# Backward loops of a delta-rule scan with TensorE in 64x64 tiles and half 0 half a step behind half 1, and nineteen expert tiles in place of twenty

### Which function is being tuned?

```python
def step(S, inp):
    qt, kt, vt, at, gft = inp
    bs1 = jnp.einsum('bhk,bhkv->bhv', kt, S)
    S1 = S + at[..., :, None] * bs1[..., None, :]
    S2 = jnp.exp(gft)[..., None] * S1
    bs2 = jnp.einsum('bhk,bhkv->bhv', kt, S2)
    S3 = S2 + at[..., :, None] * bs2[..., None, :] + kt[..., :, None] * vt[..., None, :]
    o = jnp.einsum('bhk,bhkv->bhv', qt, S3)
    return (S3, o)
...
out3 = jnp.stack([z, z, o], axis=2).reshape(B, 3 * N, H, HD)
out = out3[:, -N:]
...
scores = jax.nn.sigmoid(logits) * mask
masked_inputs = scores.T[:, :, None] * x[None, :, :]
gate_up = jnp.einsum('eth,ehf->etf', masked_inputs, gate_up_proj)
gate, up = jnp.split(gate_up, 2, axis=-1)
expert_out = jnp.einsum('etf,efh->eth', up * jax.nn.silu(gate), down_proj)
shared = jax.nn.silu(x @ w_gate.T) * (x @ w_up.T) @ w_down.T
out = shared + expert_out.sum(axis=0)
```

### What was edited?

Four things are changed. The three matmuls of the backward loops are each cut into two of 64x64, on quadrants of the array: the two sums use the diagonal quadrants, the identity matmul the other two, so its output halves are swapped and the stores of that sum swap them back. The identity matmul of the step before now stands between the two sums. Half 0 runs half a step behind half 1 in the orders of VectorE, TensorE, ScalarE and GpSimd. The tiles for rows with attention are counted singly: 19, the last pair having one tile only.

```diff
-            for i in range(NT):
-                for h in (1, 0):
-                    sums(h, i)
-                if i:
-                    for h in (1, 0):
-                        add_sum(h, i - 1)
-                else:
+            for i in range(NT):
+                if i:
+                    sums(0, i - 1)
+                sums(1, i)
+                if not i:
                     head_sum(1)
-                front(i)
+                front(uses(i))
+            sums(0, NT - 1)
...
+            QUADS = [slice(0, SUB), slice(SUB, P)]
+
             def sums(h, i):
...
-                T.matmul(bank[2 * h + 1], c["block"], work[:, h, 1], start=True, stop=True).then_inc(s_usum[h], 1)
-                T.matmul(bank[2 * h], c["minus"], work[:, h, 0], start=True, stop=True).then_inc(s_red[h], 1)
+                for r in QUADS:
+                    ins = T.matmul(bank[2 * h + 1][r], c["block"][r, r], work[r, h, 1], start=True, stop=True,
+                                   tile_position=(r.start, r.start))
+                ins.then_inc(s_usum[h], 1)
+                if i:
+                    add_sum(h, i - 1)
+                for r in QUADS:
+                    ins = T.matmul(bank[2 * h][r], c["minus"][r, r], work[r, h, 0], start=True, stop=True,
+                                   tile_position=(r.start, r.start))
+                ins.then_inc(s_red[h], 1)
...
-                T.matmul(bank[4 + h], c["ident"], vterm[:, h], start=i in (0, L1), stop=i + 1 in (L1, NT)
-                         ).then_inc(s_ba[h], 1)
+                for r in QUADS:
+                    to = P - SUB - r.start
+                    ins = T.matmul(bank[4 + h][to:to + SUB], c["ident"][r, r], vterm[r, h], start=i in (0, L1),
+                                   stop=i + 1 in (L1, NT), tile_position=(r.start, to))
+                ins.then_inc(s_ba[h], 1)
...
+            u_term(1, 0)
+            y_term(1, 0)
             step(0, 0)
+            c_keys(1)
             for i in range(1, NT + 1):
-                u_term(1, i - 1)
-                y_term(1, i - 1)
+                move_on(1, i)
+                if i not in (L1, NT):
+                    step(1, i)
                 u_term(0, i - 1)
-                if i == 1:
-                    c_keys(1)
-                move_on(1, i)
                 y_term(0, i - 1)
                 if i == L1:
+                    step(1, i)
                     move_on(0, i)
                 if i < NT:
-                    step(1, i)
+                    u_term(1, i)
+                    y_term(1, i)
                 if i != L1:
                     move_on(0, i)
                 if i < NT:
                     step(0, i)
                     front(i)
...
             for i in range(1, NT + 1):
+                if i > 1:
+                    add_u_term(0, i - 2)
                 add_u_term(1, i - 1)
-                add_u_term(0, i - 1)
...
-                for h in (1, 0):
-                    v_times_u(h, i - 1)
+                if i > 1:
+                    v_times_u(0, i - 2)
+                v_times_u(1, i - 1)
...
+        self.pairs = -(-self.need // (subs_of * U))
+        self.last = -(-self.need // subs_of) - U * (self.pairs - 1) if subs_of > 1 else U
+        self.tiles = U * (self.pairs - 1) + self.last
...
+        def used(run, k):
+
+            return run.t.last if run.t is MIXED and k == run.n - 1 else U
...
-                for u in range(U):
+                for u in range(used(run, k)):
```

More of the change, by code:

```diff
@@ L47, in __init__ @@
         self.need = (valid - E) // (P // subs_of) + E
-        self.tiles = -(-self.need // (subs_of * U)) * U
-        self.subs = subs_of * self.tiles
+        self.pairs = -(-self.need // (subs_of * U))
+        self.subs = subs_of * U * self.pairs
+        self.last = -(-self.need // subs_of) - U * (self.pairs - 1) if subs_of > 1 else U
+        self.tiles = U * (self.pairs - 1) + self.last
         self.groups = [(4 * g, min(4 * g + 4, self.n)) for g in range(-(-self.n // 4))]
@@ L403, in build @@
                 q["rstd"] = sb("rstd_" + t.name, [P, t.n])
-            q["te"] = sb("te_" + t.name, [1, t.tiles // U * 4], I32)
+            q["te"] = sb("te_" + t.name, [1, t.pairs * 4], I32)
         def xT_route(g):
@@ L445, in build @@
         assert at + 2 * U * F <= NT * 5 * P
-        e_to = sb("e_to", [P, MIXED.tiles // U, U], I32)
+        e_to = sb("e_to", [P, MIXED.pairs, U], I32)
         e_y = sb("e_y", [P, 2, U, P])
@@ L510, in build @@
                 Run(OTHERS, BESIDE, both - BESIDE, BESIDE, ((BESIDE + 1) // 2, BESIDE // 2)),
-                Run(MIXED, 0, MIXED.tiles // U, both, ((BESIDE + 1) // 2 + both - BESIDE, BESIDE // 2))]
+                Run(MIXED, 0, MIXED.pairs, both, ((BESIDE + 1) // 2 + both - BESIDE, BESIDE // 2))]
         def upper_copied(run, k, down):
@@ L724, in _ @@
                 sums = ucopy.rearrange("p a (b x) -> p (a b) x", b=B // 2)
-                sp.dma_start(scr["b"][r].rearrange("(b p) x -> p b x", p=P),
-                             sums if r else b_out.rearrange("p (b x) -> p b x", b=B)).then_inc(s_bout, 16)
-                sp.wait_ge(s_bout, 16 * (r + 1))
+                kept = sums if r else b_out.rearrange("p (b x) -> p b x", b=B)
+                for at in (0, SUB):
+                    sp.dma_start(scr["b"][r].rearrange("(b p) x -> p b x", p=P)[at:at + SUB],
+                                 kept[P - SUB - at:P - at]).then_inc(s_bout, 16)
+                sp.wait_ge(s_bout, 32 * (r + 1))
                 for vh in (0, 1):
@@ L763, in load_rows @@
                     sp.wait_ge(s_to, k - DEEP + 1)
-                sp.dma_start(e_row[:, b], x_in[:, k * U:(k + 1) * U, :]).then_inc(s_row[b], 16)
+                n = used(run, k)
+                sp.dma_start(e_row[:, b, 0:n], x_in[:, k * U:k * U + n, :]).then_inc(s_row[b], 16)
             n = 3 * SKIP
@@ L793, in _ @@
             for k in (0, 1):
-                sp.wait_ge(s_sent[k], 16 * U * ((run.n + 1 - k) // 2))
+                sp.wait_ge(s_sent[k], 16 * sum(used(run, m) for m in range(k, run.n, 2)))
         @block.scalar
@@ L907, in front @@
                         evict(kind, n, rks[:, 0:wide_of(n)], cols=wide_of(n))
-                        if i == L1 - 1:
-                            begin_again(0)
                     if kind == "c" and n >= EARLY:
@@ L1053, in piece, with copy_u @@
                              ).then_inc(s_cp, 1)
+            def copy_u(h, i):
+                act.wait_ge(s_uterm[h], i + 1)
+                act.wait_ge(s_bp[h], i + 1)
+                S.activation(ucopy[:, h], bank[2 * h + 1], ACT.Copy).then_inc(s_uc[h], 1)
             for i in range(NT):
@@ L1058, in _ @@
                         spread_rk(n)
-                for h in (1, 0):
-                    act.wait_ge(s_uterm[h], i + 1)
-                    act.wait_ge(s_bp[h], i + 1)
-                    S.activation(ucopy[:, h], bank[2 * h + 1], ACT.Copy).then_inc(s_uc[h], 1)
                 if i == L1:
+                    begin_again(1)
+                if i:
+                    copy_u(0, i - 1)
+                if i == L1:
+                    begin_again(0)
+                if i == L1 + 1:
                     copy_sums(b_out.rearrange("p (a b) -> p a b", a=2))
+                copy_u(1, i)
                 if i == PIECE_AT:
                     piece(0)
-                if i == L1 - 1:
-                    begin_again(1)
                 front(i)
+            copy_u(0, NT - 1)
             S.activation(warm[:, 2:3], eps[:], ACT.Silu)
@@ L1079, in copy_x @@
                 act.wait_ge(s_et, i + (k + run.g0 + 1))
-                S.activation(e_xT[:, b], b_x.rearrange("p (u d) -> p u d", u=U), ACT.Copy).then_inc(s_ex, 1)
+                n = used(run, k)
+                S.activation(e_xT[:, b, 0:n], b_x.rearrange("p (u d) -> p u d", u=U)[:, 0:n], ACT.Copy).then_inc(s_ex, 1)
             def silu(run, i, k, u, b):
@@ L1089, in copy_h @@
                 act.wait_ge(s_eht, i + (k + run.g0 + 1))
-                S.activation(e_hT[:], b_h.rearrange("p (u x) -> p u x", u=U), ACT.Copy).then_inc(s_ehc, 1)
+                n = used(run, k)
+                S.activation(e_hT[:, 0:n], b_h.rearrange("p (u x) -> p u x", u=U)[:, 0:n], ACT.Copy).then_inc(s_ehc, 1)
             def copy_y(run, i, k, b, written):
@@ L1101, in pair @@
                     copy_h(run, i, k)
-                    if ahead:
+                    if ahead and used(run, k + 1) > 1:
                         silu(run, i, k + 1, 1, (k + 1) % 2)
@@ L1351, in _ @@
                     route_part((23, 27, NT - 1).index(i))
+            add_u_term(0, NT - 1)
+            v_times_u(0, NT - 1)
             first = NT + 2
@@ L1416, in tokens @@
                 pool.wait_ge(s_row[b], 16 * (k // DEEP + 1))
-                G.tensor_copy(e_to[:, k], e_row[:, b, :, D]).then_inc(s_to, 1)
+                n = used(run, k)
+                G.tensor_copy(e_to[:, k, 0:n], e_row[:, b, 0:n, D]).then_inc(s_to, 1)
```

(11 more changed lines are left out.)

### What does the profiler show before the change?

How to read it: one execution, slowest core, us unless ns; L and a number is a source line. 1 busy time by engine, 2 the same in 40 slices (tenths; PEclk the granted TensorE clock), 3 DMA queues, 4 the chain that set the end, 5 groups by cost and what they waited for, 6 DMA issues and landing times.

```text
span 565.5 us, 7353 instructions
## 1 busy us (share of the span) xinstructions
PE 508.9 (90%) x2003; PEld 267.5 (47%) x2003; DVE 472.9 (84%) x813; ACT 271.3 (48%) x567; POOL 386.2 (68%) x392
## 2 busy tenths in 40 slices
PE   8799989999999999988888889889999999978992
PEld 6534434455445544334345546554554436543441
DVE  4989999999989999999978899749999998844651
ACT  4556654554455553523244446653544542832431
POOL 3278797978787887876678733445767777766644
PEclk9899999999999999999899999999999999999997
DMA  6920114940000169300061112430000000124540
GB/s 167 208 69 19 39 46 118 298 102 0 2 0 2 38 158 349 87 0 2 0 195 57 38 48 65 112 79 26 28 30 28 20 0 14 53 85 131 132 125 7
DMA packets 40635, 42.07 MB, mean 74 GB/s; under 512 B 4536, under 2 KB 33846, under 8 KB 40216
## 3 DMA queue, kind: packets, MB, share of 16 engines
q1 hardware_dynamic: 36628, 35.08, 23.0%
q0 software_dynamic: 2928, 6.09, 3.7%
q10 hardware_dynamic: 1040, 0.43, 0.3%
HBM read 24.00 MB, written 18.19 MB: 75 GB/s over the span
## 4 chain that ended last, share of the span: by engine, by line
PE 51%; DVE 24%; POOL 8%; issue 8%; ACT 4%; DMA 2%; ACTq 1%; POOLq 0%; SPq 0%; DVEq 0%
DVE grown L1720 6%; PE ps L2260 6%; PE ps L2312 5%; PE ps L2261 5%; PE ps L2270 5%; POOL grown L1318 4%; PE ps L2315 3%; DVE ps L1754 3%; PE ps L2337 3%; PE ps L2326 2%; PE ps L2002 2%; PE ps L2242 2%; PE ps L2388 2%; PE ps L2226 2%; PE ps L2391 2%
## 5 line engine op out<-in xcount | busy, mean ns | idle before, releaser
L1720 DVE TENSOR_TENSOR grown<-ps,steps 128x1536 f32<-128x1536 f32 x64 | 112.2, 1753 | 1.7 <-ACT ps L884 0.2
L1318 POOL TENSOR_TENSOR grown<-grown 128x512 f32<-128x512 f32 x64 | 80.6, 1267 | 42.7 <-DVE grown L1742 42.1
L2260 PE MATMUL ps<-grown,cst 128*128 128x512 f32 x128 | 70.2, 631 | 11.9 <-DVE grown L1720 11.5
L1063 ACT ACTIVATE uv<-ps 128x512 f32<-128x512 f32 x64 | 38.1, 597 | 67.9 <-DVE grown L1742 67.5
L1197 POOL TENSOR_TENSOR uv<-uv,steps 128x512 f32<-128x512 f32 x64 | 67.4, 1075 | 0.0
L2261 PE MATMUL ps<-grown,cst 128*128 128x512 f32 x128 | 66.8, 604 | 0.0
L2270 PE MATMUL ps<-uv,cst 128*128 128x512 f32 x128 | 60.4, 594 | 0.3 <-POOL uv L1197 0.3
L1406 POOL TENSOR_TENSOR early<-state,qT 128x512 f32<-128x512 f32 x22 | 37.9, 1725 | 31.0 <-DVE state L1734 31.0
L1742 DVE TENSOR_TENSOR grown<-ps,steps 128x512 f32<-128x512 f32 x64 | 43.5, 680 | 6.0 <-PE ps L2260 5.5
L1748 DVE TENSOR_TENSOR ps<-ps,steps 128x512 f32<-128x512 f32 x64 | 44.2, 691 | 2.8 <-PE ps L2261 2.7
L1754 DVE TENSOR_TENSOR ps<-ps,grown 128x512 f32<-128x512 f32 x60 | 41.6, 693 | 4.2 <-POOL grown L1318 3.1
(11 more groups left out here) (270 smaller groups left out, 1116.8 us busy)
## 6 DMA issues: line engine op xcount, KB each, us to landing
steps<-gate_up_proj SPq DMA_DIRECT2D x1, 4096.0 KB, 16.8
slot_rows<-no_row SPq DMA_DIRECT2D x1, 2698.5 KB, 14.2
steps<-slot_rows SPq DMA_DIRECT2D x10, 257.0 KB, 2.7
xs_others<-zeros SPq DMA_DIRECT2D x1, 2496.0 KB, 10.9
steps<-xs_others SPq DMA_DIRECT2D x19, 128.0 KB, 2.1
ys_others<-e_y SPq DMA_DIRECT2D x19, 128.0 KB, 1.8
early<-chain_m SPq DMA_DIRECT2D x4, 512.0 KB, 5.6
xf<-x SPq DMA_DIRECT2D x4, 495.0 KB
```

What stands on the lines that cost most here:

```text
L1063: S.activation(ucopy[:, h], bank[2 * h + 1], ACT.Copy).then_inc(s_uc[h], 1)
L1318: G.tensor_tensor(decayed[:, h], decayed[:, h], work[:, h, 1], ALU.add).then_inc(s_add[h], 1)
L1720: V.tensor_tensor(grown[:, :, h].rearrange("p e (x w) -> p e x w", w=HD), st, per_col(tile, FF, 3, h, HD), ALU.mult).then_inc(s_prod[h], 1)
L2260: T.matmul(bank[2 * h + 1], c["block"], work[:, h, 1], start=True, stop=True).then_inc(s_usum[h], 1)
```

### How long did it take before?

| | before |
|---|---|
| median of three runs | 567.94 us |
| the profiled execution | 567.33 us |
| its span | 565.5 us |
| PE busy | 508.9 us (90%) |
| DVE busy | 472.9 us (84%) |
| POOL busy | 386.2 us (68%) |
| ACT busy | 271.3 us (48%) |
| first and last start of L1720 (32 steps, two halves) | 22.4 and 276.7 us |
| DVE busy between 30 and 60, 60 and 90, 90 and 120, 120 and 150 us | 27.10, 29.05, 28.56, 27.84 us |
| DVE busy between 150 and 180, 180 and 210, 210 and 240, 240 and 270 us | 27.67, 27.83, 28.94, 29.00 us |
| PE busy in the same eight stretches | 27.84, 27.91, 29.42, 29.32, 29.21, 28.60, 27.16, 26.26 us |

### Did it help?

Change in run time: +9.2%.

| | before | after |
|---|---|---|
| median of four runs | 566.95 us | 619.5 us (613.94 to 622.87) |
| the profiled execution, its span | 567.33 us, 565.5 us | 613.94 us, 612.1 us |
| mean granted clock of TensorE | 0.985 | 0.930 |
| last start of the 1536-column product (first: 22.4, 22.2 us) | 276.7 us | 323.1 us |
| first addition of VectorE on a pair of tiles for rows with attention (L1952, after: L1978) to the end of the span | 44.0 us | 41.9 us |

A fourth run of the kernel before takes its median from 567.94 to 566.95 us. The changed kernel is slower: the ratio is 1.0922, 95% interval 1.0826 to 1.1018. The span grew by 46.6 us, and the last product of the backward loops starts 46.4 us later; so the loss lies in these loops.

What follows compares the result with a forecast made beforehand. VectorE was taken to bound the backward loops; 567.9 us less 7 (loop idle time), 1.5 (loop ends) and 2 (experts) gave 557.4 us, 8 times in 10 between 551.5 and 564.5.

Steps and rivals of the forecast that it cites:

- can win only the idle time between: Backward loops: the change removes no VectorE work, so only idle time between its operations, some 12.5 us, can be won.
- quadrants of the array run beside each other: Backward loops' matmuls: two diagonal quadrants cost one matmul, identity matmul runs beside them; 1.7 us instead of 2.6 per half.
- The second sum of half 1: Backward-loop step: wanted about 2.1 us after its product, comes after about 1.9, so small waits stay.
- The rival named in the prediction: Backward loops: quadrants sharing rows or columns do not overlap; second sum 0.6 us later per step, 577 us; 0.13 for slower.
- The gain in plain steps: Backward-loop steps: 7 us of some 12.5 us VectorE idle time taken as won.
- The ends of the loops: Ends of the backward loops: half 0 left alone by the skew, its sum copied sooner, gives about 1.5 us.
- Nineteen tiles in place of twenty: Experts: one store of 1.28 us and half of the last pair's work go, about 2 us.

### Why was the prediction wrong?

The changed kernel was forecast at 557.4 us and took 619.5; the kernel before took 566.95. The backward loops work on the columns in two halves, 1 and 0. For each half a step is VectorE's product of 1536 columns, two sums on TensorE, and VectorE's three operations on them; the skew is that half 0 runs half a step behind half 1.

**The main cause of the outcome: the skew left VectorE's key norms half a step behind the engines that wait for them.** Once for each group of four steps, VectorE inverts the norms of the coming group's keys, ScalarE spreads them, and TensorE transforms and goes on to the group's projections. VectorE inverts them behind half 0's product of 1536 columns. Before the change, TensorE came to this preparation after the sums of both halves, 2.7 us after the norms had been spread, and did not wait. The change put TensorE's preparation ahead of half 0's sums, but left the norms behind half 0's product on VectorE. TensorE therefore stood 4.6 us in such a step, then worked off the preparation with half 0's product ready behind it, and VectorE stood 4.2 us for the sum in one such step and 7.5 us in the longest. Moving only the norms up, and the few key products beside them, to behind half 1's product, gave 573.5 us: 46.0 of the 52.6 us lost. Moving only ScalarE's spreading behind its copies of the step gave 620.3 us in one run, so the copies were not what held the step.

The step of the prediction that failed is that the change "can win only the idle time between" VectorE's operations, about 7 of 12.5 us, so that none is added. The prediction compared the order on each engine only for the operations of the step itself. The preparation for coming steps was counted as busy time on TensorE, not as a chain VectorE to ScalarE to TensorE with an order of its own. The idle time ahead of VectorE's first operation on a sum went from 6.0 us to 42.8 us over the whole span instead of down, and the last product of the loops started 46.4 us later.

**The clock made it dearer.** Where TensorE was busy 0.43 of 4 us in such a step, the granted clock was 0.88 and in the next 4 us 0.69. Eight transforms took 2.07 us that had taken 1.05 before. The clock followed the standing and was not its reason: TensorE stood for the norms, and with the quadrants alone in the old order the kernel ran at a mean clock of 0.973 (0.985 before, 0.930 with the whole change) and took 563.2 us. How many of the 46 us are the clock's was not taken apart.

**That quadrants of the array run beside each other was right.** Two diagonal quadrants start together, and the identity matmul on the other two starts 0.01 us behind them: a first pass at 152.33 and one at 152.34 us, each 0.65 us long. The second sum of half 1, foreseen 1.9 us behind its product and wanted at 2.1, made VectorE wait only 0.17 us in a plain step, one without work for coming groups. The Trainium skill, "TensorE: Matmul & The Clock Gate", section "Part 3: Packing small matmuls — row/col tiling", says that matmuls at different tile positions overlap; this trace agrees. The Trainium skill, "TensorEngine Tiling (Array Packing)", section "Restrictions and Gotchas", says that different row tiles cannot use one PSUM bank at the same time. Here the two diagonal quadrants are different row tiles, write different partitions of one bank, and run at the same time; for such a pair the measurement decides.

**The rival named in the prediction did not occur, but its wait does where nothing overlaps.** It had the second sum late if quadrants did not overlap, by 0.6 us a step and 577 us in all. With the three matmuls whole again in the changed order the wait was 1.02 us in a plain step, and the kernel took 659.2 us in one run, the late norms included.

**The gain in plain steps: partly there, and not by the skew.** Some went from about 7.7 to 7.5 us; but others had been at 7.4 us before and went to 7.5. With the quadrants alone, in the old order, plain steps were at 7.4 us from 97 to 180 us, the last product started 4.6 us earlier, and the kernel took 563.2 us. With the whole change and the norms in time the last product still started 6.7 us later than before, so the 7 us forecast for the loops were not won even then.

**The ends of the loops: wrong sign.** About 1.5 us were to be gained there. From the start of the last product to the issue of the state's store the kernel took 7.9 us instead of 6.7; half 0 ran alone, with TensorE at its lower level (granted clock 0.50). With the norms moved up, half 0's last product started 6.15 us behind half 1's instead of 2.39. With the norms moved up and all other parts of the change in, the kernel was still 1.2% above the kernel before. By one trace this residue arises in the second loop (4.7 us between half 1's first and last product) and at its end (3.8 us more to half 0's last), after 3.6 us had been won in thirteen steps of the first. Why the second loop is slower was not tried.

**Nineteen tiles in place of twenty: right.** About 2 us were forecast. The time from VectorE's first addition for these rows to the end went from 44.0 to 41.9 us; the part was not tried alone.

### What carries over to other kernels?

If one half of a loop is moved against the other on several engines, move with it every chain that feeds coming steps, and write down for each engine which item waits for which. An item that cost nothing in the old order can stop an in-order engine that has ready work behind it. Look at step lengths one by one: here a mean of 9.5 us hid steps of 7.5 and 12.3 us, and the long ones came every fourth step, as the work on a group of four does. And try the parts of a change singly: one of its parts alone, the quadrants, made the kernel 0.5% faster, while the whole was 1.2% slower even with the norms in time.

### What did the runs show of the hardware?

Float32 matmuls of 64x512 on four quadrants run together: a sum and the identity matmul are eight instructions, two passes on each of four quadrants, and take 1.1 us (from 152.33 us to 153.41), where one whole matmul of two instructions takes 1.02. TensorE's standing cost twice here: 4.58 us without work were followed by eight transforms in 2.07 us, which had taken 1.05.
